# One block of attention, experts and norms on one core: causal masks moved to GpSimd, first stacks loaded in halves, several small steps reordered

## The chip, the cores and the metric

One core of one Trainium2 chip runs the kernel. The metric is the device time of one execution in microseconds (us), as the median of several runs.

## The reference, cut to what matters

The input x has 4 batches of 512 tokens with 256 features. Two residual sublayers follow each other: `x = x + layernorm(attention(layernorm(x)))`, then `x = x + layernorm(experts(layernorm(x)))`. Attention has 16 heads of 16 features, rotary positions on q and k, scores divided by 4, a causal mask, a softmax and an output product with Wo. The experts are 32 SwiGLU units of width 96; each token takes its 8 best by a softmax router. Everything is fp32.

```
scores = where(causal, q @ k.T / sqrt(16), -inf)
attn   = softmax(scores) @ v
y      = sum over the 8 chosen e of weight[e] * (silu(x @ w1[e]) * (x @ v1[e])) @ w2[e]
```

## The kernel before, in words

**Slots.** Each engine runs the same loop over slots, `for H in SLOTS` (line 76; H from -56 to the end). Lists of slot numbers (lines 54 to 74) say at which slot a step is issued, and the text of each engine's loop says in which order the steps of one slot stand. So an engine's program is a fixed order, and an instruction whose semaphore is not there yet holds up all that stands behind it on that engine. SyncE (SP) and ScalarE (ACT) issue the DMAs inside the same fixed orders.

**Projections.** Sixteen tiles of 128 tokens (t = 0 to 15) are normed (DVE statistics line 711, a `pow` on POOL line 438, DVE line 736), transposed on PE (SIDE), copied by ACT (line 552), multiplied by Wqkv on PE (line 949), rotated by DVE (lines 749 and 751) with a sum on POOL (line 442), and q and k are transposed back on PE (line 979). ACT writes the high part qkTh (line 559) and stores it to DRAM (`spill_high`, line 562), DVE the low part qkTl (line 759), which SP stores (`spill_low`, line 326). Tiles 0 to 6 come before slot 0 (`PROJECT_AT`, one in four slots), tiles 7 to 15 after it, one in five slots. `TURN_QK` is the slot, counted from the tile's start, at which q and k are turned: 7, 7, 7, 5, 7, 7, 15 for the first seven tiles.

**Attention.** Four heads are a group G (16 groups), whose q and k are loaded back from DRAM as stacks of high and low parts (`load_half`, line 292; two halves of partitions `par`, two head pairs h). A group has five waves. For each wave n, PE computes the scores twice. First with the query on the partitions (`scores`, line 992), eight waves ahead, so that DVE can take the maximum per query (`maxima`, line 762). After the fifth wave of a group the maxima are split in a high and a low part (`cut_maxima`, line 786), transposed on PE (line 1020), copied by ACT (line 583) and placed by two small DMAs of SP as two more rows of the q stack (line 348). Then with the key on the partitions (`weigh`, line 1023), where the maximum is subtracted by those rows; ACT takes the exponential (line 573). After five waves `weigh_values` (line 1043) multiplies by v into OB. The causal mask of the first pass is added by PE from bf16 copies `ident_b` and `mask_b` (line 989) while n < 43, and by DVE after that (line 774). The mask of the second pass is added by PE (line 1034) while n < `POOLED` = 36; from wave 36 on POOL sets the masked weights to zero after the exponential (`mask_weights`, line 466, one select for waves 0 and 3 of a group, two for the others), and `weigh_values` waits for it (line 1048). `weigh` of wave n stands at slot 2n, the select of wave n in POOL's slot 2n + 1, ahead of POOL's other steps of that slot, and `weigh_values` of group G at slot 10(G + 1).

**Closes.** Per tile the attention result is transposed, multiplied by Wo, normed by DVE (statistics line 711, `post_norm` line 825) with a `pow` of POOL (line 448), added to x by POOL (line 453), normed again (POOL lines 456 and 459), transposed, split for the experts (POOL line 464) and routed. The first four closes start at slots 45, 49, 53 and 57.

**Experts.** From slot 71 on there is a step every two slots: gate product (PE line 1115), tanh (ACT 631), `gate_silu` on DVE (856 and 860), up product, `hidden` on DVE (865), its high part (ACT 637) and low part (POOL 488), and the down product two steps later (PE 1147). Weights are loaded by SP, split by ACT (622, 624) and POOL (479, 482) at `CUT_AT`, `CUT_AT + 1`.

```
    for H in SLOTS:                                        # DVE, shortened
        hidden; rotate; post_norm (tiles 0 to 3); maxima
        cut_maxima (same slot as the fifth maximum)
        normalise; gate_silu; ...; project; low_parts; post_norm (from tile 4); close
```

## Time and profile before

| | us |
|---|---|
| median of 3 runs | 715.29 (715.05 to 715.94) |
| the profiled execution, its own time | 715.88 |
| its span from first to last instruction | 714.1 |
| TensorE busy | 660.7 (93%) |
| VectorE busy | 504.5 (71%) |
| GpSimd busy | 463.8 (65%) |
| ScalarE busy | 325.3 (46%) |

The profile shows the one profiled execution; its time is its span and 1.8 us around it. PE is TensorE, PEld its weight loads, DVE is VectorE, ACT ScalarE, POOL GpSimd, SP SyncE. L749 is line 749 of the kernel before. An idle time in brackets stands before the instruction and names what ended it.

### The profile page before, as it was taken

The numbers are of one execution on the slowest core, as the hardware profiler recorded it, in microseconds if no ns is written. First come the engines' busy times: TensorE is split into PE (matmuls) and PEld (weight loads), VectorE is DVE, ScalarE is ACT, GpSimd is POOL, SyncE is SP. The second block draws the span as 40 slices with busy tenths as digits, with TensorE's granted clock in tenths as the row PEclk, the third lists the DMA queues.
The fourth block names the chain that finished last, engine by engine and source line by source line (L and its number), as shares of the span: only waits on it lengthen the run. The fifth ranks groups of instructions, "written<-read, shape, count | busy, mean of one in ns | idle before, by whom it ended". The sixth has DMA issues, their size and how long they took to land.

```text
span 714.1 us, 11721 instructions
## 1 busy us (share of the span) xinstructions
PE 660.7 (93%) x3992; PEld 527.2 (74%) x3992; DVE 504.5 (71%) x874; ACT 325.3 (46%) x545; POOL 463.8 (65%) x408
## 2 busy tenths in 40 slices
PE   7869999878899999999999999999999999999995
PEld 3546666666578878877778888878788878788884
DVE  6777776657577786868787665768765577867775
ACT  2214444435445454545554555534543434544432
POOL 4612222442366577866587968878989978898872
PEclk9999999889999999999999999999999999999998
DMA  3566555512463434344442324344543454455530
GB/s 119 164 182 157 141 148 135 144 26 56 91 188 112 119 113 128 115 144 114 124 138 82 114 97 146 110 126 148 161 127 112 147 151 150 156 167 158 166 92 29
DMA packets 70562, 90.98 MB, mean 127 GB/s; under 512 B 9192, under 2 KB 43496, under 8 KB 70504
## 3 DMA queue, kind: packets, MB, share of 16 engines
q1 hardware_dynamic: 60816, 84.28, 40.6%
q10 hardware_dynamic: 9688, 5.97, 3.0%
q8 instruction: 32, 0.52, 0.3%
q14 instruction: 26, 0.21, 0.1%
HBM read 78.94 MB, written 10.75 MB: 126 GB/s over the span
## 4 chain that ended last, share of the span: by engine, by line
PE 66%; DVE 15%; issue 8%; POOL 7%; ACT 2%; ACTq 0%; DMA 0%; DVEq 0%; SPq 0%; POOLq 0%
PE GU L1115 28%; PE AC L1147 13%; PE OB L1054 5%; PE AC L949 5%; DVE negmax L782 4%; PE SW L1039 4%; POOL qkTl L488 3%; PE SW L1013 2%; PE SIDE L949 2%; POOL w13l L479 2%; PE GU L1013 2%; DVE rope_cos L856 1%; DVE SW L774 1%; DVE rope_cos L860 1%; PE GU L989 1%
## 5 line engine op out<-in xcount | busy, mean ns | idle before, releaser
L488 POOL TENSOR_TENSOR qkTl<-rope_cos,qkTh 128x512 fp32r<-128x512 f32 x96 | 132.6, 1381 | 83.8 <-ACT qkTh L637 83.6
L1115 PE MATMUL GU<-xh,w13h 128*128 128x512 f32 x384 | 157.8, 411 | 10.4 <-DVE rope_cos L856 9.5
L1115 PE MATMUL GU<-xl,w13h 128*128 128x512 f32 x384 | 152.0, 396 | 0.0
L1115 PE MATMUL GU<-xh,w13l 128*128 128x512 f32 x384 | 151.9, 396 | 0.0
L479 POOL TENSOR_TENSOR w13l<-w13f,w13h 128x768 fp32r<-128x768 f32 x64 | 127.1, 1986 | 13.1 <-ACT w13h L622 13.1
L573 ACT ACTIVATE probs<-SW 128x1024 f32<-128x1024 f32 x80 | 82.1, 1026 | 105.6 <-PE SW L1039 100.8
L631 ACT ACTIVATE rope_cos<-GU 128x512 f32<-128x512 f32 x96 | 57.4, 598 | 149.3 <-PE GU L1115 140.5
L860 DVE TENSOR_TENSOR rope_cos<-rope_cos,wqkv_sb 128x512 f32<-128x512 f32 x96 | 121.0, 1260 | 3.3
L856 DVE SCALAR_TENSOR_TENSOR rope_cos<-rope_cos,GU 128x512 f32<-128x512 f32 x96 | 65.5, 682 | 47.8 <-ACT rope_cos L631 47.8
L1115 PEld LDWEIGHTS GU<-xh,w13h 128*128 128x128 f32 x384 | 72.7, 189 | 26.0 <-DVE rope_cos L856 9.2
L1115 PEld LDWEIGHTS GU<-xh,w13l 128*128 128x128 f32 x384 | 72.5, 189 | 17.2
L1115 PEld LDWEIGHTS GU<-xl,w13h 128*128 128x128 f32 x384 | 72.8, 190 | 11.6
L865 DVE TENSOR_TENSOR rope_cos<-rope_cos,GU 128x512 f32<-128x512 f32 x96 | 65.9, 687 | 19.9 <-PE GU L1115 14.1
L482 POOL TENSOR_TENSOR w2l<-w2f,w2h 128x768 fp32r<-128x768 f32 x32 | 63.6, 1986 | 4.9 <-ACT w2h L624 4.9
L637 ACT CAST qkTh<-rope_cos 128x512 fp32r<-128x512 f32 x96 | 58.8, 613 | 14.7 <-DVE rope_cos L865 14.4
L1147 PE MATMUL AC<-w2h,qkTh 128*128 128x256 f32 x384 | 63.6, 287 | 0.3 <-ACT qkTh L637 0.3
L1147 PE MATMUL AC<-w2h,qkTl 128*128 128x256 f32 x384 | 61.7, 283 | 0.2 <-POOL qkTl L488 0.2
L1147 PE MATMUL AC<-w2l,qkTh 128*128 128x256 f32 x384 | 61.4, 282 | 0.0
L1147 PEld LDWEIGHTS AC<-w2h,qkTh 128*128 128x128 f32 x384 | 56.1, 189 | 6.6 <-ACT qkTh L637 0.5
L1039 PE MATMUL SW<-qs,ks 128*128 128x512 f32 (+3 forms) x256 | 57.3, 336 | 2.5 <-DVE negmax L782 2.5
L442 POOL TENSOR_TENSOR rope_cos<-rope_cos,sin_xnT 128x512 f32<-128x512 f32 x16 | 20.7, 1295 | 56.9 <-DVE sin_xnT L751 56.9
L774 DVE TENSOR_TENSOR SW<-SW,mask_s 128x512 f32<-128x512 f32 (+1 forms) x37 | 21.8, 589 | 45.0 <-PE SW L1013 44.7
(129 smaller groups left out, 1081.2 us busy)
## 6 DMA issues: line engine op xcount, KB each, us to landing
w13f<-w SPq DMA_DIRECT2D x64, 384.0 KB, 3.4
w2f<-w SPq DMA_DIRECT2D x32, 384.0 KB, 3.5
wqkv_sb<-gT_dram SPq DMA_DIRECT2D x64, 192.0 KB, 3.4
wqkv_sb<-gT_dram SPq DMA_DIRECT2D x64, 128.0 KB, 3.5
qk_dram<-qkTh ACTq DMA_DIRECT2D x32, 128.0 KB, 2.0
qk_dram<-qkTl SPq DMA_DIRECT2D x32, 128.0 KB, 2.5
wqkv_sb<-gT_dram SPq DMA_DIRECT2D x64, 64.0 KB, 3.3
qs<-qk_dram SPq DMA_DIRECT2D x30, 128.0 KB
```

The lines of the kernel that those rows point to most:

```text
L479: nc.gpsimd.tensor_tensor(w13l[:, r % 2, c], w13f[:, c], f32(w13h[:, r % 2, c]), ALU.subtract).then_inc(w_split[c], 1)
L482: nc.gpsimd.tensor_tensor(w2l[:, r % 2], w2f[:], f32(w2h[:, r % 2]), ALU.subtract).then_inc(w_split[c], 1)
L488: nc.gpsimd.tensor_tensor(hidl[:, s % 2], hid[:, s % 2], f32(hidh[:, s % 2]), ALU.subtract).then_inc(hidl_ready, 1)
L573: nc.scalar.activation(probs[:, n % RING], SW[:], ACTF.Exp).then_inc(exp_done, 1)
L631: nc.scalar.activation(hid[:, s % 2], GU[:, 0], ACTF.Tanh, scale=0.5).then_inc(tanh_ready, 1)
L637: nc.scalar.copy(hidh[:, s % 2], hid[:, s % 2]).then_inc(hidh_ready, 1)
L856: nc.vector.scalar_tensor_tensor(hid[:, s % 2], hid[:, s % 2], 1.0, GU[:, 0], ALU.add, ALU.mult).then_inc(silu_ready, 1)
L860: nc.vector.tensor_tensor(hid[:, s % 2], hid[:, s % 2], gateB[:, s % GRING], ALU.mult).then_inc(gated, 1)
L865: nc.vector.tensor_tensor(hid[:, s % 2], hid[:, s % 2], GU[:, 1], ALU.mult).then_inc(hid_ready, 1)
L1039: last = nc.tensor.matmul(SW[:, par, col:col + N], ks[:, k, h, par, j * P:(j + 1) * P], qs[:, k, h, j * P:], start=(n >= POOLED and e == 0 ...
L1115: last = nc.tensor.matmul(GU[:, part], w[:, r % 2, kc, (2 * j + part) * P:(2 * j + part + 1) * P], xx[:, kc, t0:t0 + SEQ], start=(kc == 0 ...
L1147: last = nc.tensor.matmul(AC[:, k // 2, (k % 2) * EMB:(k % 2 + 1) * EMB], hh[:, s % 2, k * P:(k + 1) * P], w[:, r % 2, j, :], start=(s % P ...
```

## The change

Nine edits in one diff. (1) `POOLED` is 0: PE adds no mask in the second pass any more, POOL selects for every wave. (2) The first group's stacks are loaded in two halves, pair h = 0 first, each half on a semaphore of its own; SP and ACT issue eight DMAs each in place of four, ACT's two slots later. The stacks of group 1 are loaded by SP alone. (3) q and k of tiles 5 and 6 are turned later (19 and 16 slots after their start). (4) The stack of group 1 is cleared by POOL after the third `pow`, not by DVE at the start; the rows of ones are placed by ACT at slots -35 and -2 in place of the start and -16. (5) The constants `ident_b`, `mask_b` and `mask_s` are made by ACT at slot -37; before, DVE made the first two at slot -28 and ACT the third at -10. (6) `cut_maxima` stands one slot later on DVE; `post_norm` of the first four closes stands behind the maximum of its slot. (7) From tile 7 on SP stores the high parts too. (8) The maxima of group 0 are placed by SP and ACT, one DMA each. (9) The first three weight splits stand at slots 29, 37 and 39 in place of 40, 42 and 44.

```diff
@@ -46,7 +46,7 @@
 SLOTS_STACK = 4
-POOLED = 36
+POOLED = 0
@@ -54,7 +54,7 @@
 PROJECT_AT = [-46 + 4 * t for t in range(BEFORE_W)] + [5 * t for t in range(TILES - BEFORE_W)]
-TURN_QK = [7] * 3 + [5] + [7] * (BEFORE_W - 5) + [15] + [4] * (TILES - BEFORE_W)
+TURN_QK = [7] * 3 + [5] + [7] * (BEFORE_W - 6) + [19, 16] + [4] * (TILES - BEFORE_W)
@@ -68,7 +68,7 @@
 GATE_LOAD_AT = [max(STEP_AT[s - GRING] + 3 if s >= GRING else FIRST, GT_AT[s // PER] + 3) for s in range(STEPS)]
-CUT_AT = [40 + 2 * c for c in range(CHUNKS)] + [STEP_AT[s] + 1 for s in range(STEPS - PARTS)]
+CUT_AT = [29, 37, 39] + [STEP_AT[s] + 1 for s in range(STEPS - PARTS)]
@@ -216,6 +216,7 @@
         s_load = [sem(f"s_load{k}") for k in range(SLOTS_STACK)]
+        s_second = sem("s_second")
@@ -280,6 +281,11 @@
+        def place_row(engine, G, par):
+            row = 64 * par + TERMS
+            engine.dma_start(f32(qs[row:row + 2, G % SLOTS_STACK]).rearrange("c h (i t) -> c (h i) t", t=P),
+                             maxT[16 * par:16 * par + 16]).then_inc(s_max_in, 16)
@@ -292,13 +298,16 @@
             b, g, k = G // PERB, G % PERB, G % SLOTS_STACK
-            for which in range(2):
-                both = qk_dram[b, which].rearrange("(a r d) m t -> r (d m) a t", r=2, d=HD)
-                high = qk_dram[b, which, :, which].rearrange("(a r d) t -> r d a t", r=2, d=HD)
-                row = 64 * par
-                stack = ks[:, :, :, par] if which else qs
-                engine.dma_start(f32(stack[row:row + 2 * HD, k]), both[par, :, 2 * g:2 * g + 2]).then_inc(s_load[k], 16)
-                engine.dma_start(f32(stack[row + 2 * HD:row + TERMS, k]), high[par, :, 2 * g:2 * g + 2]).then_inc(s_load[k], 16)
+            row = 64 * par
+            for first, last in ((0, 1), (1, 2)) if G == 0 else ((0, 2),):
+                done = s_second if first else s_load[k]
+                for which in range(2):
+                    stack = ks[:, :, :, par] if which else qs
+                    both = qk_dram[b, which].rearrange("(a r d) m t -> r (d m) a t", r=2, d=HD)
+                    high = qk_dram[b, which, :, which].rearrange("(a r d) t -> r d a t", r=2, d=HD)
+                    pairs = slice(2 * g + first, 2 * g + last)
+                    engine.dma_start(f32(stack[row:row + 2 * HD, k, first:last]), both[par, :, pairs]).then_inc(done, 16)
+                    engine.dma_start(f32(stack[row + 2 * HD:row + TERMS, k, first:last]), high[par, :, pairs]).then_inc(done, 16)
@@ -323,8 +332,14 @@
-            def spill_low(t):
+            def spill(t):
                 b, cols = t // QT, slice((t % QT) * P, (t % QT + 1) * P)
+                if t >= BEFORE_W:
+                    sp.wait_ge(qkTh_ready, t + 1)
+                    alone(sp)
+                    for k in range(2):
+                        sp.dma_start(qk_dram[b, k, :, k, cols].rearrange("(w p) t -> p w t", p=P),
+                                     f32(qkTh[:, t % 2, 2 * k:2 * k + 2])).then_inc(s_spill_high[t % 2], 16)
@@ -342,16 +357,14 @@
                 clear_maxima(G)
-                for par in ((0,) if G < 2 else (0, 1)):
+                for par in ((0,) if G == 0 else (0, 1)):
                 alone(sp)
-                for par in range(2):
-                    row = 64 * par + TERMS
-                    sp.dma_start(f32(qs[row:row + 2, G % SLOTS_STACK]).rearrange("c h (i t) -> c (h i) t", t=P),
-                                 maxT[16 * par:16 * par + 16]).then_inc(s_max_in, 16)
+                for par in range(1 if G == 0 else 2):
+                    place_row(sp, G, par)
@@ -394,7 +407,7 @@
                     if step == TURN_QK[t] + 1:
-                        spill_low(t)
+                        spill(t)
@@ -437,6 +450,9 @@
                                             ).then_inc(ln1_scale, 1)
+                    if t == 2:
+                        for part in range(3):
+                            blank(1, part)
@@ -538,10 +554,12 @@
-            place_ones(0)
-            def place_mask():
+            def constants():
+                act.wait_ge(s_ident, 16)
                 act.wait_ge(s_mask, 16)
+                nc.scalar.copy(ident_b[:], ident_f[:]).then_inc(s_mask_s, 1)
+                nc.scalar.copy(mask_b[:], mask_f).then_inc(s_mask_s, 1)
@@ -557,7 +575,8 @@
                     nc.scalar.copy(qkTh[:, t % 2], qkT_bank(t).rearrange("p (w n) -> p w n", w=4)).then_inc(qkTh_ready, 1)
-                    spill_high(t)
+                    if t < BEFORE_W:
+                        spill_high(t)
@@ -581,6 +600,10 @@
                 nc.scalar.copy(maxT[:], OB[0:32, 0:P]).then_inc(maxT_ready, 1)
+                if G == 0:
+                    act.wait_ge(maxT_ready, 1)
+                    alone(act)
+                    place_row(act, 0, 1)
@@ -659,12 +682,12 @@
                     copy_output(n // NWAVE - 1)
-                if H == -10:
-                    place_mask()
+                if H == PROJECT_AT[2] + 1:
+                    constants()
                     copy_maxima(TURN_MAX.index(H))
-                if H == -16:
-                    place_ones(2)
+                if H in (PROJECT_AT[3] - 1, -2):
+                    place_ones(0 if H < -2 else 2)
@@ -684,10 +707,9 @@
                     close(T, step)
-                for G, step in at_slot(H, LOAD_AT[:2]):
-                    if step == 0:
-                        wait_stacks(act, G)
-                        load_half(act, G, 1)
+                if H == LOAD_AT[0] + 2:
+                    wait_stacks(act, 0)
+                    load_half(act, 0, 1)
@@ -702,9 +724,6 @@
             nc.vector.memset(vs[:, :, :, :, HD], 1.0).then_inc(s_ones, 1)
-            nc.vector.memset(f32(qs[:, 1]), 0.0).then_inc(s_blank[1], 1)
-            for h in range(2):
-                nc.vector.memset(f32(ks[:, 1, h]), 0.0).then_inc(s_blank[1], 1)
@@ -715,11 +734,6 @@
-            def constants():
-                dve.wait_ge(s_ident, 16)
-                dve.wait_ge(s_mask, 16)
-                nc.vector.tensor_copy(ident_b[:], ident_f[:]).then_inc(s_prep, 1)
-                nc.vector.tensor_copy(mask_b[:], mask_f).then_inc(s_prep, 1)
@@ -766,7 +780,7 @@
                 if n == EARLY:
-                    dve.wait_ge(s_mask_s, 1)
+                    dve.wait_ge(s_mask_s, 3)
@@ -893,19 +907,15 @@
                 n = H // 2
-                if H == PROJECT_AT[QT] + 2:
-                    constants()
                     rotate(t, step)
-                for T, step in at_slot(H, CLOSE_AT[:QT]):
-                    post_norm(T, step)
                     maxima(SCORES_AT.index(H))
-                if H in SCORES_AT[NWAVE - 1::NWAVE]:
-                    cut_maxima(SCORES_AT.index(H) // NWAVE)
+                if H - 1 in SCORES_AT[NWAVE - 1::NWAVE]:
+                    cut_maxima(SCORES_AT.index(H - 1) // NWAVE)
@@ -923,8 +933,7 @@
                 for T, step in at_slot(H, CLOSE_AT):
-                    if T >= QT:
-                        post_norm(T, step)
+                    post_norm(T, step)
@@ -996,8 +1005,11 @@
                 if n == 0:
-                    pe.wait_ge(s_prep, 4)
+                    pe.wait_ge(s_prep, 2)
+                    pe.wait_ge(s_mask_s, 3)
                 wait(pe, max_done, n if n >= LEAD else n - 1)
+                if n == 2:
+                    pe.wait_ge(s_second, 128)
```

## Rows read from the trace of the kernel before

**Rows 1.** Busy time by stretch: us, PE, PEld, DVE, ACT, POOL, clock, DMA, GB/s.
```profile
68.00:85.64 17.64, 16.99 (x121) 11.32 (x125) 12.80 (x28) 8.31 (x13) 3.64 (x4) 1.00 0.58 150
120.93:142.00 21.07, 17.53 (x113) 12.29 (x115) 11.80 (x24) 9.42 (x14) 9.77 (x8) 0.84 0.56 156
142.00:180.00 38.00, 31.98 (x247) 23.27 (x250) 22.97 (x61) 17.45 (x31) 12.00 (x16) 0.91 0.19 48
```

**Rows 2.** Tile xt, first 20 us: its loads, from issue to landing.
```profile
DMA to landing us min/median/max: 3.2/4.2/4.9
```

**Rows 3.** Timeline of the start, 0 to 15 us: start, us, what.
```profile
0.79 0.40 SPq L308 DMA_DIRECT2D xt<-x  x1
4.85 0.91 DVE L707 MEMSET ks<- 128x1024 f32 x1 [0.16 <-issue]
5.68 0.37 DVE L711 BATCH_NORM_STATS2 ln_stat<-xt 128x6 f32<-128x256 f32 x1
8.73 3.44 PE L949 MATMUL AC<-wqkv_sb,sin_xnT 128*128 128x512 f32 x4 [0.46 <-ACT sin_xnT L552]
13.71 1.96 PE L949 MATMUL AC<-wqkv_sb,sin_xnT 128*128 128x512 f32 x4 [0.22 <-DVE sin_xnT L751]
```

**Rows 4.** Timeline from 28 to 53 us: constants, first stacks, first scores, slot 0.
```profile
28.35 1.80 DVE L721 CAST ident_b<-ident_f 128x128 bf16<-128x128 f32 x1
...
31.12 0.36 ACTq L300 DMA_DIRECT2D qs<-qk_dram  x1
...
37.05 0.71 PE L1013 MATMUL GU<-ks,qs 128*128 128x512 f32 x2
...
42.14 1.34 ACTq L537 DMA_DIRECT2D ks<-xh  x2
...
46.44 0.27 PE L989 MATMUL AC<-mask_b,ident_b 128*128 128x128 bf16 x2 [1.83 <-issue]
...
52.60 1.96 PE L949 MATMUL AC<-wqkv_sb,sin_xnT 128*128 128x512 f32 x4 [1.01 <-DVE negmax L778]
```

**Rows 5.** Groups by line, whole span: busy us, mean ns; idle before.
```profile
L472 POOL TENSOR_SCALAR_AFFINE_SELECT probs<-probs 128x256 f32<-128x256 f32 x71 | 32.5, 475 | 13.8 <-ACT probs L573 13.8
```

**Rows 6.** Chain of waits, one mask of two blocks in the second pass.
```profile
76.60 0.22 PE SW L989 x2
```

**Rows 7.** Timeline around slots 8 to 10, the end of group 0.
```profile
66.52 0.15 DVE L716 TENSOR_SCALAR ln_var<-ln_mv 128x1 f32<-128x1 f32 x1
66.75 0.55 POOL L438 TENSOR_TENSOR ln_rstd<-ln_var,half 128x1 f32<-128x1 f32 x1 [0.77 <-DVE ln_var L716]
...
67.93 2.35 PE L1054 MATMUL OB<-probs,vs 128*17 128x512 f32 x32
```

**Rows 8.** Timeline from 134 to 156 us, the first closes.
```profile
134.29 1.13 PE L949 MATMUL AC<-wo_sb,vs 128*128 128x256 f32 x4 [1.94 <-ACT vs L590]
...
140.52 1.23 POOL L459 TENSOR_SCALAR vs<-xt,post_mv,post_rstd 128x256 f32<-128x256 f32 x1
...
141.98 2.45 PE L1054 MATMUL OB<-probs,vs 128*17 128x512 f32 x32
...
155.95 0.61 PE L989 MATMUL GU<-mask_b,ident_b 128*128 128x256 bf16 x2 [2.19 <-DVE negmax L782]
```

**Rows 9.** Waits of PE, whole span: us in total, times, longest.
```profile
PE GU L1115 <- DVE rope_cos L856: 9.5, 10, 1.3
```

**Rows 10.** Timeline around slots 83 to 85, a cut in the experts' stage.
```profile
218.71 0.28 DVE L790 CAST maxhl<-negmax 128x16 fp32r<-128x16 f32 x1
...
219.46 0.26 DVE L801 RECIPROCAL o_inv<-OB 128x16 f32<-128x16 f32 x1
...
220.92 0.47 PE L1115 MATMUL GU<-xh,w13h 128*128 128x512 f32 x1 [0.97 <-DVE rope_cos L856]
...
221.77 0.69 DVE L865 TENSOR_TENSOR rope_cos<-rope_cos,GU 128x512 f32<-128x512 f32 x1
...
222.85 0.27 PE L1020 MATMUL OB<-ident_f,maxhl 128*32 128x128 f32 x1
```

## The prediction, made before the changed kernel was run

> **What bounds the kernel now.** I read busy time by stretch first [rows 1]. After the start PE is the fullest engine (16.99 of 17.64 us in a period of five waves, 68 to 85.64 us), but the reader is to see two more things: ACT and POOL have room there (8.31 and 3.64 us), and from 121 to 180 us, where the first closes are, the granted clock is below 1. At 0.84 over 21.07 us and 0.91 over 38.00 us, and with two levels only (1.2 and 2.4 GHz), that is 21.07 x 0.16 / 0.5 = 6.7 us and 38.00 x 0.09 / 0.5 = 6.8 us at the lower level. Then I read the timeline of each stage that the diff touches [rows 2 to 4, 7, 8, 10], the groups by line for the price of a select [rows 5], the chain of waits for that of a PE mask [rows 6], and PE's waits [rows 9]. In the experts' stage PE waits long for one thing only, `gate_silu` (L856): ten times, 9.5 us. Eight of these ten stand in the slots 73, 83, ... 143, where DVE also cuts the maxima.
>
> **The start, to the first slot (edits 2 to 5, 8).** DVE clears group 1's stack with three memsets of 0.91 us, the last ending at 5.76, then starts the first norm at 5.68 [rows 3]. The first tile's load is issued at 0.79; its landing took 3.2 to 4.9 us [rows 2, 3], so it is there between 4.0 and 5.7 and, as the first issued, I take 4.4: gain 1.3. PE's first q-k product took 3.44 us where the next took 1.96 [rows 3]; PE had been waiting for DVE's first norm just before. With that wait nearly gone the clock may hold, worth 3.44 - 1.96 = 1.5 (ends 0 and 1.5; I take 1.5, for its cause goes). POOL now has the three memsets, 2.7 us by DVE's row, between the third and fourth `pow`, where it waited for DVE: the sum of tile 0 and the fourth `pow` move behind them, and tile 3's norm waits: I take 1.2, between 0 and the whole 2.7. ACT's two DMAs of ones, 1.34 us [rows 4], now stand ahead of tile 1's copy and hold DVE, which waits for that copy, for nearly as long; tiles 2 and 3 can take up part of it, so I take 0.5 (ends 0 and 1.34). Constants on ACT: three copies in a pause, nothing; without the pause 0.9. So the first stacks are asked for 1.3 + 1.5 - 1.2 - 0.5 = 1.1 earlier.
>
> From the issue at 31.12 to the first scores at 37.05 it takes 5.9 us [rows 4]. A half is half the bytes, but ACT's queue is blocked by eight issues instead of four, and tile 5's value copy, which PE needs before the scores, stands behind them; I give the halves 0.9, so the maxima start 2.0 earlier. Next, PE stands 1.83 us before 46.44 for group 1's stacks, whose second half ACT issued late; SP alone issues all of them some 3 us earlier, and that wait goes. What is late next are tiles 5 and 6: their turns, ACT copies and stores now follow each other just there, and about 0.9 comes back. Tile 7's product (52.60) then comes 2.0 + 1.8 - 0.9 = 2.9 earlier. A lower clock in that stretch may come or go; I take **2.5** (0.5 to 4).
>
> **Slots 0 to 44 (edits 1, 7).** Removed: 36 waves of PE masks, 0.22 us for two blocks [rows 6], half of that (an estimate) for one. Added: 57 selects of 0.475 us on POOL [rows 5], 27 us in an engine that is busy 3.64 of 17.64 [rows 1]. What counts is the last wave of each group, for OB now waits for its select. In POOL's order this select stands behind tile t's `pow`, which waits for DVE's variance: variance at 66.52 to 66.67, `pow` 66.75 to 67.30, two selects to 68.25, OB at 68.3 instead of 67.93 [rows 5, 7]. DVE's own run up to the variance has no gap, so it does not move. That loses 0.35 per period; in the period's other half one mask of 0.22 falls out of the chain [rows 6]. Between -0.5 and +0.55 (all masks on the chain) per period I take zero for three periods; at slot 40 no `pow` stands before the select, gain **0.3**. In all -2.1 to 2.2. ACT's stores go to SP, whose queue waits most of the time: nothing there, and if SP were late, the high part's buffer is needed again only two tiles (8.8 us) later.
>
> **Slots 44 to 70, the first closes (edits 1, 6, 7, 9).** Gains: PE's wait of 1.94 us at 134.29 [rows 8], ended by ACT, which had two stores and a weight cast ahead of its copy; both leave that place. The norm behind the maximum frees PE earlier (one such wait is 2.19 us [rows 8]), but its `post_norm` now delays the sum on POOL and so the next statistics on DVE; I keep 0.5 of each of three closes, 1.5. PE masks of twelve waves, 12 x 0.18 = 2.1, two thirds on the path: 1.4. Of the 13.5 us at the lower clock, which cost PE at most 6.8 us, some goes with its gaps; I take a quarter, 1.7 (0 to 5). Losses: the last select before slot 50 stands in POOL behind close 0's second norm, which ended at 141.75 just before OB at 141.98 [rows 8]. That chain (DVE, POOL, DVE, POOL) moves up only by 2, PE by more, so PE waits about 3.6 us before OB; at slot 60 the same behind close 3's `pow`, 1.35. Sum 1.94 + 1.5 + 1.4 + 1.7 - 3.6 - 1.35 = **1.6** (-3 to 8). Edit 9 costs nothing by itself: at slots 29 to 40 ACT and POOL have the room of the first row [rows 1]; without that room a cast or a split would hold up the copy behind it.
>
> **The experts' stage (edit 6).** At slot 83 the cut runs from 218.71 to 219.46, and PE waits 0.97 us for `gate_silu` [rows 10]; without the cut 0.2 are left. But the cut now follows `hidden` (221.77 to 222.46, then 0.75 earlier), and the transpose of the maxima, at 222.85, stands ahead of a down product in PE's order: it comes to 222.1 and finds the cut done at about 222.35. So 0.75 is won and 0.26 given back. Done in the same way from the same five rows of each of the eight slots (the second of them stands in rows 10), the nets lie between -0.6 (groups whose last `hidden` ends after the old transpose) and +1.3, sum **1.5** (-2 to 5.5, the latter near 8 x 0.7 with nothing given back).
>
> The page "Advanced Engine Details and Errata" of the Trainium skill (VectorE Performance Modes) speaks against this change: the second SBUF port of VectorE is shared with GpSimd, and two-port vector instructions and GpSimd's block each other. First the row: the cast L721 took 1.80 us [rows 4] while POOL's sum of tile 4 ran, so the trace agrees for a cast. By the rule each of the seven cuts before slot 70 could wait for a select, 7 x 0.475 = 3.3 us less gain; by my sum nothing, since these cuts have slack until PE's transpose.
>
> **Sum.** 2.5 + 0.3 + 1.6 + 1.5 = 5.9. The profiled execution took 715.88; less 5.9 is 710.0. It lies 0.59 above the median shown, so the forecast is 709.4. What a measurement of this kernel can tell from no change is about 0.2%, 1.4 us.
>
> **Rivals.** (a) *The clock holds through the closes.* For it: the 1.94 and 2.19 us gaps [rows 8] lie in the two stretches where it falls [rows 1]. Against: a new gap of 3.6 us before OB. Then 5 us of the 6.8 come back in place of 1.7, and the wait before OB is partly covered: 704. (b) *Given back.* The start's gain is lost to ACT's longer queue (ones, eight issues, stores of tiles 5 and 6) and the cut's to PE's transposes; only the closes are left: 715.29 - 1.6 = 713.7, about no change. (c) *The selects make it slower.* One mechanism: in POOL's fixed order the last select of a group stands behind steps that wait for DVE, and OB waits for it. If it is late by 1.5 us rather than 0.35 at the first four groups and by 5 rather than 3.6 at slot 50, PE loses 4 x 1.15 + 1.4 = 6.0, and a lower clock of some 7 us, 3.4 more, follows: 709.4 + 9.4 = 718.8. It decides from about 6 us of added waits. For it: POOL already waits long for DVE in this stage; against it: DVE's run before the variance is gapless and known. (d) *The port.* The page's rule as a mechanism of this kernel: selects hold cuts back past PE's transposes, 709.4 + 3.3 = 712.7; the chance is small, since DVE reads scores from PSUM here. That the change does nothing at all is excluded: the masks leave PE's program.
>
> **Numbers.** Forecast (706.5 to 712) 0.42; (a) 0.18; (b) 0.18; (c) 0.17; (d) 0.05. Half of (b) and 0.03 of (c) fall within 0.2%: faster 0.42 + 0.18 + 0.05 + 0.09 = 0.74, same 0.12, slower 0.14. The bounds of the four terms, taken as independent, are about 7 us wide to each side; leaving out half of (c) and the lower part of (a), the range is 702.5 to 716.5.
>
> **What would show it.** Right: first norm at about 4.5 us; first product of tile 7 before 50.5; OB of group 0 waiting for L472 by some 0.4; the OB at slot 50 waiting some 3.6 us for POOL; no wait of PE at the wo product; shorter waits for L856 and new ones of the transposed maxima for L792. Wrong: a clock of 1 through the closes (a), waits for L472 above 1 us in every group (c), or the first scores no earlier than now (b).

## The result, and the profile after

The changed kernel took 717.0 us (median of 14 executions, 715.38 to 721.94), before 711.46 (14, 709.03 to 715.94): a ratio of 1.0078, interval 1.0056 to 1.0100. It is 5.5 us slower. Forecast were 709.4 and a range up to 716.5, so sign and range are wrong. The forecast was worked out from 715.29, the median of the first three executions; from 711.46 the same gain of 5.9 would give 705.6, so the miss is larger than the bare times show.

One caution for all that follows: the traced execution of before (715.88, mean clock 0.980) is among the longest of its kernel, that of after (715.58, 0.989) among the shortest, so the two traces seem to tie. Over the 96 executions of before that the experiments list with their clock, 0.001 of clock goes with 0.53 us (a fitted line). Stages are therefore compared where both ran at a clock of 1, and prices are taken from medians.

The start of after, timeline (start, us, what, idle before and its releaser):

```profile
4.07 0.43 DVE L730 BATCH_NORM_STATS2 ln_stat<-xt 128x6 f32<-128x256 f32 x1 [1.51 <-DMA xt<-x]
7.18 1.98 PE L958 MATMUL AC<-wqkv_sb,sin_xnT 128*128 128x512 f32 x4 [0.46 <-ACT sin_xnT L570]
10.48 1.94 DVE L750 TENSOR_SCALAR xn<-xt,ln_mv,ln_rstd 128x256 f32<-128x256 f32 x1
...
18.38 1.94 ACTq L553 DMA_DIRECT2D ks<-xh  x2
20.37 0.59 ACT L577 CAST qkTh<-SW 128x512 fp32r<-128x512 f32 x1 [1.77 <-issue]
23.98 1.96 PE L958 MATMUL AC<-wqkv_sb,sin_xnT 128*128 128x512 f32 x4 [1.87 <-DVE sin_xnT L765]
...
33.28 1.51 ACTq L310 DMA_DIRECT2D qs<-qk_dram  x1
35.80 0.37 ACT L573 COPY vs<-AC 128x256 f32<-128x256 f32 x1 [4.67 <-issue]
36.22 1.88 PE L958 MATMUL AC<-wqkv_sb,sin_xnT 128*128 128x256 f32 x4 [2.23 <-ACT vs L573]
```

The first norm and the first product are early, as forecast (5.68 and 8.73 in [rows 3]). Then it goes again: a norm takes 1.94 us beside POOL's memsets, the ones hold ACT's copy until 20.37 and PE 1.87 us behind it, and the eight stack issues hold ACT's copy until 35.80 and PE 2.23 us. The first scores come at 38.08, where they came at 37.05 [rows 4].

PE's waits in the whole span (total, times, longest), to be laid beside [rows 9]:

```profile
PE OB L1032 <- DVE maxhl L806: 10.9, 9, 1.8
...
PE OB L1066 <- POOL probs L488: 7.2, 5, 3.8
...
PE GU L1127 <- DVE rope_cos L870: 3.5, 5, 1.1
```

The last line is the wait for `gate_silu`, 9.5 us before. The first two are new: transposes waiting for the cut, which were one wait of 1.8 us before, and OB products waiting for the last select. Stretches with the first closes (us, PE, PEld, DVE, ACT, POOL, clock, DMA, GB/s), to be laid beside [rows 1]:

```profile
120.00:142.00 22.00, 17.12 (x118) 11.79 (x117) 13.21 (x26) 11.67 (x18) 10.85 (x16) 1.00 0.53 143
142.00:164.00 22.00, 15.43 (x113) 10.71 (x117) 12.99 (x36) 8.70 (x17) 13.46 (x23) 1.00 0.20 50
```

The clock holds here, where it stood at 0.84 to 0.91 in before's trace. In the start it is the other way: from 36 to 54 us after's trace ran at 0.80, before's at 0.91. The OB products of groups 0 to 4 (timeline):

```profile
69.80 2.35 PE L1066 MATMUL OB<-probs,vs 128*17 128x512 f32 x32 [0.63 <-POOL probs L488]
87.85 2.35 PE L1066 MATMUL OB<-probs,vs 128*17 128x512 f32 x32 [0.90 <-POOL probs L488]
105.72 2.35 PE L1066 MATMUL OB<-probs,vs 128*17 128x512 f32 x32 [0.73 <-POOL probs L488]
124.07 2.35 PE L1066 MATMUL OB<-probs,vs 128*17 128x512 f32 x32 [1.20 <-POOL probs L488]
144.31 2.35 PE L1066 MATMUL OB<-probs,vs 128*17 128x512 f32 x32 [3.78 <-POOL probs L488]
```

The periods are 18.05, 17.87 and 18.35 us, at a clock of 1, where they were 17.64. The longest of them, to slot 40, has a cause of its own, in edit 9. POOL's split of slot 38 (`CUT_AT` = 37) now stands ahead of the last select of group 3:

```profile
120.84 1.03 ACT L592 ACTIVATE probs<-SW 128x1024 f32<-128x1024 f32 x1
121.16 1.83 POOL L495 TENSOR_TENSOR w13l<-w13f,w13h 128x768 fp32r<-128x768 f32 x1
122.94 0.76 POOL L488 TENSOR_SCALAR_AFFINE_SELECT probs<-probs 128x256 f32<-128x256 f32 x2
```

The exponential that this select masks ends at 121.87, so the split holds it back by 1.1 us, and OB waits 1.20.

### The profile page after: what moved, and what is told of

Its sections match the earlier page's. It is cut to its first block, busy times and chain, and to the rows that moved or that the text cites. A ratio compares the mean times of both kernels' runs of the same rounds, so it can differ in the third digit from the quotient of the medians.

```text
span 713.9 us, 11648 instructions
## 1 busy us (share of the span) xinstructions
PE 650.1 (91%) x3920; PEld 517.7 (73%) x3920; DVE 506.2 (71%) x869; ACT 324.7 (45%) x547; POOL 487.4 (68%) x468
## 4 chain that ended last, share of the span: by engine, by line
PE 60%; DVE 18%; POOL 10%; issue 8%; ACT 2%; ACTq 1%; DMA 0%; DVEq 0%; POOLq 0%
PE GU L1127 28%; PE AC L1159 14%; PE OB L1066 5%; DVE negmax L796 5%; PE AC L958 4%; PE SW L1051 3%; POOL qkTl L504 3%; PE SW L1025 2%; POOL w13l L495 2%; PE SIDE L958 2%; DVE rope_cos L870 1%; DVE rope_cos L874 1%; DVE SW L788 1%; DVE maxhl L806 1%; DVE rope_cos L879 1%
## 5 line engine op out<-in xcount | busy, mean ns | idle before, releaser
L504 POOL TENSOR_TENSOR qkTl<-rope_cos,qkTh 128x512 fp32r<-128x512 f32 x96 | 130.4, 1358 | 80.1 <-ACT qkTh L660 79.8
L874 DVE TENSOR_TENSOR rope_cos<-rope_cos,wqkv_sb 128x512 f32<-128x512 f32 x96 | 123.0, 1281 | 3.3
L488 POOL TENSOR_SCALAR_AFFINE_SELECT probs<-probs 128x256 f32<-128x256 f32 x128 | 56.4, 458 | 35.0 <-ACT probs L592 35.0
L958 PE MATMUL AC<-wqkv_sb,sin_xnT 128*128 128x512 f32 (+1 forms) x128 | 50.4, 518 | 8.5 <-DVE sin_xnT L765 3.2
```

The lines of the kernel that those rows point to most:

```text
L504: nc.gpsimd.tensor_tensor(hidl[:, s % 2], hid[:, s % 2], f32(hidh[:, s % 2]), ALU.subtract).then_inc(hidl_ready, 1)
L874: nc.vector.tensor_tensor(hid[:, s % 2], hid[:, s % 2], gateB[:, s % GRING], ALU.mult).then_inc(gated, 1)
L958: last = nc.tensor.matmul(dst, a[:, c], w[:, c], start=(c == 0), stop=(c == KC - 1))
```

## The experiments

Each is compared with before on its own chip, and its ratio is to that. Before's median on these chips lay between 711.5 and 713.2 us, so a difference in us between runs of different chips is good to about 2 us. In the order of the runs: first parts undone in the changed kernel, then parts added to before.

**e1**, no edit.

> The kernel of before, unchanged, for its trace on another chip. Its profiled execution took 715.88 us at a mean clock of 0.980, but its other executions took 709 to 713. Theory (the clock): the stretch from 120 to 164 us, where the clock stood at 0.85 in the shown trace, runs at a higher clock here; the granted clock is 0.99 or more over the span, and the span is some 5 us shorter, all of it gained between the groups' OB products at slots 40 and 60. Rival: the clock there is as low as before, and the 5 us lie in another stage.

One execution: 715.09 us, clock 0.982. Neither case is clean: from 120 to 142 us the clock was 0.97 (0.85 before), from 142 to 164 it was 0.87, and between 0 and 28.5 us lower than before. The dips move about between executions; the periods do not (17.65).

**e2**

```diff
-                if H - 1 in SCORES_AT[NWAVE - 1::NWAVE]:
+                if H in SCORES_AT[NWAVE - 1::NWAVE]:
```

> The changed kernel with the cut of the maxima back in the slot of their last wave; all else stays changed. The changed kernel stands 5.5 us above before. Theory: the cut one slot on gave back at PE's transposes what it won, and lost some 2 us more between 372 and 437 us; with it back the excess falls to about 3.5 us (ratio 1.004 to 1.006), and PE's waits for the cut at the maxima's transposes fall from 10.9 us to under 3. Rival (the selects carry all of it): the excess stays at 5 us or more. Rival (the cut carries all of it): the ratio is within 0.001 of 1.

714.67 us, 1.0068 (1.0037 to 1.0100): too wide to tell the cases apart; the cut is weighed in e5, e9 and e16. In the trace 9.2 us of waits for `gate_silu` are back, and none at the transposes for the cut.

**e3**

```diff
-POOLED = 0
+POOLED = 36
```

> The changed kernel with the masks of the first 36 waves of the weights back on PE; all else stays changed. Theory: the five waits of the OB products for the last select of a group, 7.2 us, go, and 36 PE masks, some 4 to 6 us of PE time of which two thirds are on the path, come back; the net is a gain of 2 to 4 us, and the ratio 1.002 to 1.005. Rival (the selects carry nothing, the masks cost as much): within 1 us of the changed kernel, ratio 1.0065 to 1.009. Rival (they carry all of it): ratio 1.001 or less.

709.42 us, 0.9974 (0.9955 to 0.9993): 7.6 us less than the changed kernel, and below before. The second rival holds: the selects carry more than the whole excess. The periods are 17.65 again and no OB product waits for POOL. Laid beside after's trace (spans 706.4 and 713.9), 1.4 us are won up to the OB product of group 0, where after's clock was also lower, 1.3 in the three periods, 4.8 between the OB products of groups 3 and 6, and nothing behind that.

**e4**

```diff
-            for first, last in ((0, 1), (1, 2)) if G == 0 else ((0, 2),):
+            for first, last in ((0, 2),):
...
-                if H == LOAD_AT[0] + 2:
-                    wait_stacks(act, 0)
-                    load_half(act, 0, 1)
+                for G, step in at_slot(H, LOAD_AT[:2]):
+                    if step == 0:
+                        wait_stacks(act, G)
+                        load_half(act, G, 1)
```

> The changed kernel with the first stacks loaded whole again, half of each group by ACT at the slots of before: four DMAs of ACT for group 0 instead of eight, two slots earlier, and four for group 1; all else stays changed. In the trace of the changed kernel the eight issues hold ACT from 30.98 to 35.75 us, and the copies of the values of tile 5, on which PE waits 2.23 us, stand behind them; the first scores come at 38.1 us where they came at 37.05. Theory: the first scores come 1 to 2 us earlier than in the changed kernel, its PE wait of 2.23 us goes, and group 1's stacks come late again by up to 1.8 us; the sum of both is a gain of 0 to 2 us, ratio 1.005 to 1.0075. Rival (halves gained as forecast): slower than the changed kernel by about 1 us, ratio 1.009.

715.43 us, 1.0059 (1.0036 to 1.0082): as the theory, and not as the forecast, but within the noise of the changed kernel. PE's wait of 2.23 us is gone in the trace, but the first scores come at 37.78, 0.3 us earlier and not 1 to 2.

**e5** The edits of e2 and e3 together.

> The changed kernel with the masks of the first 36 waves back on PE and the cut of the maxima back in its old slot; the start, the stores, the norms and the early casts stay changed. With PE's masks alone it took 709.4 us (ratio 0.9974), and in that trace PE still waits 10.7 us for the cut at the maxima's transposes, and loses 2.35 us against before between the OB products of groups 12 and 14. Theory (the two are separate terms): those 2.3 us come back, the time is near 707, ratio 0.992 to 0.996. Rival (the cut's move pays for itself elsewhere): the waits for gate_silu come back, 6 us, and the time stays at 709 or above, ratio 0.997 or more.

706.61 us, 0.9908 (0.9877 to 0.9938), 2.8 below e3, and by the ratios 4.7: beside PE's masks the cut is a term of its own.

**e6**

```diff
+def pooled(n):
+    return n >= 36 or n % NWAVE != NWAVE - 1
...
-                if n < POOLED:
+                if not pooled(n):
```

> The changed kernel with PE masking the weights of the last wave of each of the first seven groups, seven waves of 36; POOL keeps the other 29. Theory (the place of the last select decides): the OB product no longer waits for a select that stands behind POOL's waits for DVE; PE's waits for POOL before OB fall from 7.2 us to under 2, and the time falls from 717.0 to about 710 to 712, ratio 0.998 to 1.001, most of the way to the 709.4 that it takes with all 36 waves masked by PE. Rival (any select on POOL costs, by the port or by what stands behind it in POOL's queue): 714 to 716, ratio 1.003 to 1.006.

706.02 us, 0.9909 (0.9876 to 0.9942). More than the theory asked: it is 11 us below the changed kernel and 3.4 below e3. No OB product before slot 120 waits for POOL, and the periods are 17.26 us. So four selects a group win about 0.4 us against PE's masks, and the fifth, the last, loses all.

**e7** The kernel of before with one line changed.

```diff
-POOLED = 36
+POOLED = 0
```

> The kernel of before with one edit, POOL masking the weights from the first wave on. Theory: the period between 68 and 121 us grows from 17.65 to 18 us or more, PE waits for POOL before each of the first five OB products, 3 to 4 us at slot 50, and the time is 4 to 8 us above before, ratio 1.006 to 1.011. Rival (it costs only beside the other edits, which made PE earlier than POOL): the OB product at slot 50 waits under 1.5 us, since PE comes there late in any case, and the ratio is under 1.003.

714.27 us, 1.0021 (1.0002 to 1.0040): the rival. Alone, the same edit costs 1.5 us, not 7.6. The wait at slot 50 is there but short:

```profile
137.19 0.53 PE L989 MATMUL GU<-mask_b,ident_b 128*128 128x256 bf16 x2 [2.25 <-DVE negmax L782]
139.91 0.77 POOL L472 TENSOR_SCALAR_AFFINE_SELECT probs<-probs 128x256 f32<-128x256 f32 x2
141.04 3.85 PE L1054 MATMUL OB<-probs,vs 128*17 128x512 f32 x32 [1.18 <-ACT probs L573]
```

PE stood 2.25 us for the norm at 137.19 and comes late to OB; OB starts 0.36 us after the last select's end, so it is the select that ends the 1.18 us, whatever the row names.

**e8** e3 with this on top.

```diff
+                for T, step in at_slot(H, CLOSE_AT[:QT]):
+                    post_norm(T, step)
                 if H in SCORES_AT:
...
-                    post_norm(T, step)
+                    if T >= QT:
+                        post_norm(T, step)
```

> The changed kernel with the masks of the first 36 waves back on PE, and the norm of tiles 0 to 3 back ahead of the maximum in DVE's order; all else stays changed. With PE's masks alone it took 709.4 us, and its closes (OB product of group 3 to that of group 6) took 48.7 us at a clock of 1 where those of before took 55.8 at 0.87 to 0.97. Theory (the order of the norm is a main part of that): the closes take 51 us or more, the clock falls below 1 in them, and the time rises by 2 to 5 us, ratio 1.000 to 1.004. Rival (the stores on SP and the early casts did it): no more than 1 us above 709.4, ratio under 0.9985.

711.41 us, 0.9994 (0.9970 to 1.0018), 2.0 above e3. Between the OB products of groups 3 and 6 it takes 51.9 us against 48.7, and the clock falls to 0.92 from 142 to 164: the trace is the theory's. The ratio lies between the two cases, and its interval covers both.

**e9** The edits of e6 and e2 together.

> The changed kernel with PE masking the last wave of each of the first seven groups, and the cut of the maxima back in its old slot. Theory: the two terms add: 706.0 us for the first alone, less the 2.3 to 2.8 us that the cut gave back with PE's masks; the time is 703 to 704.5, ratio 0.985 to 0.989, and PE waits under 1 us in all for the cut at the transposes of the experts' stage. Rival (what the cut loses is hidden once PE no longer waits for selects): 705.5 to 706.5, ratio 0.990 or more.

705.08 us, 0.9915 (0.9892 to 0.9938). The time is 0.9 below e6 and lies between the two cases; the ratio is no lower than e6's 0.9909, and its interval leaves the theory's 0.985 to 0.989 out. By the times the cut's place cannot be told from nothing here; in the traces the stretch between the OB products of groups 12 and 14 takes 65.2 us, as in before, where after, e3 and e6 take 67.5.

**e10** e9 with edits 2 to 5 and 8 taken back: the hunks of the change shown above, reversed, among them

```diff
-TURN_QK = [7] * 3 + [5] + [7] * (BEFORE_W - 6) + [19, 16] + [4] * (TILES - BEFORE_W)
+TURN_QK = [7] * 3 + [5] + [7] * (BEFORE_W - 5) + [15] + [4] * (TILES - BEFORE_W)
```

> The kernel with PE's masks in the last waves and the cut back, with the whole start as before: group 1's stack cleared by DVE, ones placed at the start, constants by DVE, whole stacks with ACT's half at the slots of before, the turns of tiles 5 and 6 and the placing of group 0's maxima as before. Theory (the start was worth nothing): its first norm comes 1.2 to 1.6 us later, but the turns of tiles 5 and 6 stand no longer in front of the norm of tile 7, ACT issues half as many DMAs before the first scores, and the first product of tile 7 comes within 0.5 us of where it was; the time is within 1 us of that kernel with the changed start. Rival (the forecast): the start is worth 2.5 us, and the time is 2 to 3 us higher.

704.01 us, 0.9893 (0.9873 to 0.9913), the lowest median of all. The whole start is worth -1.1 us by the medians; a gain of 2.5 is excluded. The two traces say the other sign: e9's, whose clock held at 1 through the start, asks for tile 7's first product at 51.34 and has a span of 700.5, and e10's, at 0.91 from 0 to 20 and from 36 to 54 us, asks for it at 52.80 and has 702.0. So the sign stays open.

**e11** (the first hunk; SP's store goes with it) and **e12** (the second), each on e9.

```diff
-                    if t < BEFORE_W:
+                    if t < TILES:
                         spill_high(t)
...
-CUT_AT = [29, 37, 39] + [STEP_AT[s] + 1 for s in range(STEPS - PARTS)]
+CUT_AT = [40 + 2 * c for c in range(CHUNKS)] + [STEP_AT[s] + 1 for s in range(STEPS - PARTS)]
```

> The kernel with PE's masks in the last waves and the cut back, with the stores of the high parts of tiles 7 to 15 back on ACT. Theory (the stores were a part of the gain of the closes): PE's wait of 1.9 us for ACT's copy in the first close returns, two issues of 0.45 us each stand ahead of ACT's copies in every period, and the time is 1 to 3 us higher, ratio higher by 0.0015 to 0.004. Rival (SP's place gains nothing, the norm and the clock did it): within 0.7 us.

> The kernel with PE's masks in the last waves and the cut back, with the first three casts and splits of the experts' weights back at slots 40, 42 and 44. Theory (the early casts took a cast of 0.83 us from ahead of ACT's copy and a split of 1.8 to 2 us from POOL ahead of the selects of slots 41 to 50): 1 to 3 us higher, the OB product of slot 50 waits for POOL or ACT. Rival (they lay beside other work in either place, as forecast): within 0.7 us.

704.44 us, 0.9914 (0.9886 to 0.9942), and 705.56, 0.9915 (0.9889 to 0.9942): the rival in both, nothing to be seen. PE's wait at the first wo product is 1.06 and 0.36 us in their traces, none in e9's, 1.94 before [rows 8]: each edit removes a part of it, and the end does not move. Both ran with PE masking the last waves, so e12 cannot show what the early split costs the last select of group 3 in the changed kernel.

**e13** and **e14**: before with the norm behind the maximum, alone and with `POOLED = 0`.

```diff
-                for T, step in at_slot(H, CLOSE_AT[:QT]):
-                    post_norm(T, step)
                 if H in SCORES_AT:
...
-                    if T >= QT:
-                        post_norm(T, step)
+                    post_norm(T, step)
```

> The kernel of before with one edit, the norm of tiles 0 to 3 behind the maximum in DVE's order; masks stay on PE. Theory (this order is the one part of the change with a gain, and POOL's masks hide it): PE reaches the OB products of slots 50 and 60 earlier, the closes take about 3 us less (between the OB products of groups 3 and 6 under 54 us where before took 55.8 to 57.2), and the time is 2 to 5 us below before, ratio 0.993 to 0.997. Rival (the gain needs the stores on SP or the early casts as well): ratio 0.998 or more.

> The kernel of before with two edits, the norm of tiles 0 to 3 behind the maximum and all masks on POOL. POOL's masks alone took a ratio of 1.0021. Theory (they interact: once PE comes to slot 50 early, it waits there for the last select behind the close's second norm): PE waits 3 to 4 us for POOL before that OB product, where with POOL's masks alone it waited 1.2 us for ACT; the order of the norm gains no more than 1 us beside them, ratio 1.001 to 1.006, 3 us or more above the norm alone. Rival (the two add): ratio as much below 1.0021 as the norm alone stands below 1.

708.76 us, 0.9938 (0.9917 to 0.9959), and 714.98, 1.0036 (1.0011 to 1.0060): the theory in both. With PE's masks the new order gains 0.62%; with POOL's it gains nothing. The weight splits stand in their old slots in e7 and e14, and there OB at slot 40 does not wait (periods of 17.17 and 17.16), where it waits 1.20 to 1.23 us in after, e2 and e4, which have the early splits. The timeline of e14 before the OB product of slot 50:

```profile
140.18 0.55 POOL L456 TENSOR_TENSOR post_rstd<-post_var,half 128x1 f32<-128x1 f32 x1 [1.17 <-DVE post_var L716]
140.83 1.23 POOL L459 TENSOR_SCALAR vs<-xt,post_mv,post_rstd 128x256 f32<-128x256 f32 x1
142.02 0.76 POOL L472 TENSOR_SCALAR_AFFINE_SELECT probs<-probs 128x256 f32<-128x256 f32 x2
143.15 3.72 PE L1051 MATMUL OB<-probs,vs 128*17 128x512 f32 x32 [3.79 <-POOL probs L472]
```

Counted from group 3's OB product (121.21 in e14, 119.40 in e7), PE is ready for OB after 18.15 us here and after 20.46 in e7 (start less wait), while the last select ends after 21.57 and 21.28. The norm's order brings PE 2.3 us forward and the select not at all.

**e15** e13 with `pooled` of e6 in addition.

> The kernel of before with two edits, the norm of tiles 0 to 3 behind the maximum, and POOL masking the weights but for the last wave of each of the first seven groups, which stays on PE. Theory: the period between 68 and 121 us is 17.3 us as in the kernels with that split, no OB product waits for POOL, and the time is 703 to 706, ratio 0.988 to 0.993, the same as with all other edits beside them: the rest of the change is worth nothing. Rival (the stores, the early casts and the start do carry a part): 707 or more, ratio 0.9945 or more.

705.25 us, 0.9888 (0.9858 to 0.9918): two edits give all that the best kernels have.

**e16** before with the edit of e2 reversed: the cut alone goes one slot on.

> The kernel of before with one edit, the cut of the maxima one slot later. Theory: PE's waits for gate_silu fall from 9.5 to about 3.5 us and its waits for the cut at the transposes rise to 8 to 11 us; up to the OB product of group 11 the stage stays within 0.3 us of before, and between those of groups 12 and 14 it loses 2.3 us; the time is 1.5 to 3 us above before, ratio 1.002 to 1.004. Rival (forecast): 1 to 2 us below before, ratio 0.997 to 0.999.

715.05 us, 1.0030 (1.0009 to 1.0051): the theory. `gate_silu` falls from 9.5 to 3.5 us as forecast, and the transposes wait 10.7. The cut of group 15, on DVE and on POOL (timeline of e16):

```profile
415.58 0.68 DVE L865 TENSOR_TENSOR rope_cos<-rope_cos,GU 128x512 f32<-128x512 f32 x1
416.18 0.34 DVE L790 CAST maxhl<-negmax 128x16 fp32r<-128x16 f32 x1
416.44 1.80 POOL L482 TENSOR_TENSOR w2l<-w2f,w2h 128x768 fp32r<-128x768 f32 x1
416.55 1.73 DVE L792 TENSOR_TENSOR maxhl<-negmax,maxhl 128x16 f32<-128x16 f32 x1
```

A step of 0.17 us takes 1.73 and ends with POOL's split. Four of the seven cuts of this stage have such a step (1.2 to 1.74 us), in e16 and in the changed kernel alike. In the old place one of seven had (1.15 us).

**e17** on e16 and **e18** on e10: POOL's split behind its low part.

```diff
-                for k, step in at_slot(H, CUT_AT):
-                    if step == 1:
-                        weights_low(k // CHUNKS, k % CHUNKS)
                 for s, step in at_slot(H, STEP_AT[:STEPS]):
                     if step == 2:
                         hidden_low(s)
+                for k, step in at_slot(H, CUT_AT):
+                    if step == 1:
+                        weights_low(k // CHUNKS, k % CHUNKS)
```

> The kernel of before with the cut of the maxima one slot later, and POOL's split of the experts' weights behind its low part of the hidden values in a slot where it has both. With the cut one slot later alone, four of the seven cuts in the experts' stage have a step that takes 1.2 to 1.74 us in place of 0.17, each beside a split of POOL of 1.8 us, and the time was 1.003 of before. Theory (the cut loses by running beside POOL's split, with which it shares a way to SBUF): the splits now start behind the cut, every step of the cut takes under 0.4 us, PE waits at the maxima's transposes under 8 us in place of 10.7, most of the 2.3 to 3.9 us between the OB products of groups 12 and 14 come back, ratio 0.999 to 1.001, unless the later splits delay the selects. Rival (the cut loses by its place behind the hidden product alone): the waits stay at 10 us or more, ratio 1.002 or more.

> The fastest kernel so far (the start as before, the norm behind the maximum, the last wave of each early group masked by PE, the cut in its old place; 704.0 us, ratio 0.9893), with POOL's split of the experts' weights behind its low part of the hidden values. Theory (steps of VectorE between two buffers in SBUF take 0.17 to 0.7 us alone and up to 2.4 beside a split): the cut's long steps (1.15 us in group 9) go and PE's waits for gate_silu fall below the 9.4 us of that kernel, and the time falls by 0 to 2 us, ratio 0.987 to 0.9895. Rival (the same collisions come at another place, and the later splits hold up selects): PE waits for selects at OB in the experts' stage, and it is slower, ratio over 0.9905.

758.05 us, 1.0638 (1.0604 to 1.0672), and 765.52, 1.0750 (1.0718 to 1.0782). No case foresaw that size; the rival of e18 has the sign. For the mechanism the steps of e17 still speak: all seven cuts have steps of 0.17 to 0.33 us again. The transposes wait 2.4 us instead of 10.7, but PE itself is late in this kernel, so that fall is not the cut's alone. The splits are late for their own reader, as PE's waits in e17 show:

```profile
PE GU L1115 <- issue: 26.9, 16, 2.3
...
PE GU L1115 <- POOL w13l L479: 6.8, 5, 2.2
...
PE OB L1020 <- DVE maxhl L792: 2.4, 2, 1.8
```

"issue" is a wait whose releaser the profile does not show; that it is the weights' chain too was not tested.

## Why the prediction was wrong

The forecast's 5.9 us of gain and the 5.5 of loss, by the medians of kernels that isolate each part (us, at 711.5; plus is a gain):

| part | forecast | measured |
|---|---|---|
| start (edits 2 to 5, 8) | +2.5 | -1.1, not told from 0 (e10, e9) |
| masks on POOL with the norm's order (1, 6) | 0.3 + 1.5 + 1.4 + 1.7 - 3.6 - 1.35 = -0.05 | -2.6 (e14) |
| ... of it the norm's order alone | +1.5 and some of the clock | +4.4 (e13) |
| ... of it the masks alone | | -1.5 (e7) |
| stores of late tiles (7) | +1.94 | 0 (e11) |
| cut one slot on (6) | +1.5 | -2.1 (e16) |
| sum | +5.9 | -5.8 |

That the measured parts add up to nearly the 5.5 is partly luck. They come from different kernels, each is good to about 2 us, and edit 9 beside POOL's masks (about 1.2 us by the wait at slot 40) is in none of them; no run takes edit 9 back beside POOL's masks.

*The last select of a group.* The steps were seen rightly: OB waits for it behind `pow` and the close's norms, 3.6 us at slot 50 forecast, 3.78 measured. Two terms were mis-sized, and a third was put at nothing. Per period a wait of 0.35 was set against 0.22 of masks and the net taken as zero; up to slot 30 the wait measured 0.63 to 0.90 and the two periods grew by 0.41 and 0.23 us. A select's end and the OB product lie 0.25 us apart (69.55 to 69.80), and PE, freed of its masks, comes still earlier while POOL's chain, which hangs on DVE, does not. At slot 40, where no `pow` stands before the select and 0.3 was to be won, the period grew by 0.71: "Edit 9 costs nothing by itself" failed, for the early split stands there in place of the `pow`. And the order of the norm was priced at 0.5 a close beside the masks as if the two added. They do not: e13 gains 4.4 us, and with all selects on POOL that gain turns into the wait before OB. The masks that cost 1.5 us alone cost 7.6 where PE is early and the splits are early too.

*"So 0.75 is won and 0.26 given back."* This was worked out at group 9 and done alike for the other slots, from rows that show the cut at its old place. The first half held: 6.0 us less for `gate_silu`. Given back were 8.8 us in seven groups (group 9 lost 0.68, not 0.26), for the cut starts later at the new place than was taken, and in four groups its steps are longer there. In groups 9, 12 and 13 (0.68, 1.14, 1.22) the cut simply stands behind `hidden`, which waits for PE's last product. In the other four (1.24, 1.24, 1.46, 1.84) POOL's split ran beside it, and in groups 10 and 11 POOL's low part of the hidden values beside the second step; with steps of 0.17 us the cut of group 10 would have been done near 250.6, before PE was ready at 251.7, and by the same working on the four groups about 5.6 of the 8.8 us are the long steps' (an estimate from their rows). That is rival (d)'s mechanism at a place it did not name: it spoke of selects and the cuts before slot 70, and these cuts all kept their 0.17 us up to slot 50, where no step of POOL ran beside them.

The page "SBUF — State Buffer" of the Trainium skill (SBUF: two separate sides) says that a VectorE instruction in a two-port mode, or one with two SBUF inputs against a GpSimd one that reads SBUF, shares a pair of ports with GpSimd: whichever of the two starts first has the pair for its whole length, and the other one blocks fully. The rows of e16 agree: the step has two inputs, `negmax` and `maxhl`, starts 0.11 us behind the split, and 416.55 plus 1.73 is the end of the split at 418.24, to 0.04 us.

*The start.* First norm and first product came as forecast; the step "about 0.9 comes back" failed. All of it came back: the norm beside POOL's memsets, the ones, ACT's eight issues ahead of tile 5's copy ("I give the halves 0.9": PE lost 2.23 there), and the turns of tiles 5 and 6. Which of these carried how much is not shown; only the halves were taken back alone (e4), within the noise. Tile 7's first product came at 53.02, where the forecast wanted it before 50.5. A part of that is this execution's clock (0.80 from 36 to 54 us): with the same start at a clock of 1 it came at 51.34 in e9, still too late.

*The closes.* PE's wait at the wo product went, and the clock held through the closes as in rival (a), in the traces of the changed kernel, e3 and e9; in those of e2 and e4, which have the changed kernel's closes, it fell to 0.92 from 142 to 164 us. In the changed kernel the wait before OB stood in place of the gain. *The stores* cost nothing, as forecast, and won nothing either: the 1.94 us had slack behind it. *The early casts* do the same in e12, but not in the changed kernel, as said of slot 40.

Of the rivals, (c) had the mechanism and nearly the time (718.8); its condition, 1.5 us late in every group, was not met. It took (b), start and cut given back, beside it.

## What to carry to other kernels

When work moves from the busiest engine to one with room, ask for the last piece before each consumer, not for the sum: leaving the last wave on PE turned a loss of 5.5 us into a gain of more than 5 (e6). Price two edits together where one makes an engine early and the other makes it wait: their gains do not add. A step that is moved must be laid beside what the other engines do at the new place, in every repetition, not in one, and beside what waits behind it in its own engine's order.

## What was not expected of the hardware

A VectorE step on 128x16 elements took 1.2 to 1.74 us in place of 0.17 beside POOL subtractions of 1.3 to 1.8 us, and tile 2's norm took 1.94 us beside POOL's memsets where tile 7's took 0.40 at 50.14 in the same trace; of the rows ahead of the prediction only the cast of [rows 4] shows such a thing. From one execution of before to the next the mean clock lay between 0.977 and 0.992 and the time between 708.5 and 716.1 us, so that one trace of each kernel could not show the sign of this change.
